# A 16-expert mixture in units of 64 slots, two side by side, with weights copied from a streamed ring

## What was changed

Sublayer 5 takes the form of sublayer 11. Its 1600 rows go to at most 40 units of 64 slots, 20 pairs. Tokens are stationary, 64 columns for each half, and the weights move, 512 columns at a time. The hidden rows are turned before the down product. Experts' weights come once each, in the order of the experts, into a ring of four places of 1.5 MB (the first four by plain transfers, the later ones by transfers that are skipped when the unit has the expert of the unit before). VectorE copies each unit's up part and down part from the ring to four places. The ring lies where the next sublayer's weights would go, so these are loaded after the last copy. The functions that were for sublayer 11 alone serve both, and sublayer 11's buffers move.

```diff
-    g = np.asarray(i["L1_ffn_experts_gate_up"]).reshape(16, 4, 128, 4, 128).transpose(0, 2, 3, 1, 4).reshape(16 * 128, 2048)
+    g = np.asarray(i["L1_ffn_experts_gate_up"]).reshape(16, 4, 128, 512).transpose(0, 2, 1, 3).reshape(16 * 128, 2048)
...
-        c.NO = (T * kk - kk) // 128
-        c.NT = E + c.NO
-        c.units = n == 11
-        if c.units:
-            c.NO, c.U = 0, 2 * (((T * kk - E) // 64 + E + 1) // 2)
-            c.NT = c.U // 2
+        c.U = 2 * (((T * kk - E) // 64 + E + 1) // 2)
+        c.NT = c.U // 2
...
-            c.R = 4
-            c.places = lambda: [(self.ar(12096, 3072), stored), (self.ar(0, 3072), [("choice", n, "gates")]),
-                                (self.ar(3072, 3072), [("indices", n), ("ends", n)]),
-                                (self.ar(21280, 3072), [("proj", "sdown", n, NB - 1)])]
+            c.YB = [self.ar(at, 2048) for at in (0, 2048, 12288, 14336)]
+            c.R, c.early, c.own = 4, (0, 1), ("up", "down")
+            c.LR = self.M[:, NB * (L + 384) + SLOT:NB * (L + 384) + SLOT + 4 * 3072]
+            ups = [self.ring[:, 0:2048], self.ar(4096, 2048), self.ar(6144, 2048), self.ar(12288, 2048)]
+            downs = [self.ar(at, 1024) for at in (14336, 15360, 21280, 22304)]
+            c.WU = [(ups[i], downs[i]) for i in (3, 0, 1, 2)]
...
-            stages = [("fetch", 0), ("fetch_w", 1), ("xturn", 2), ("xf", 2), ("up", 3), ("down", 4), ("give", 5)]
+            stages = [("xturn", 3), ("hturn", 6), ("place_up", 4), ("up", 5), ("place_down", 5), ("xf", 3), ("down", 6), ("give", 7), ("fetch", 0)]
...
-        self.turns([(P[:, 0:128], c.HI[:, i % 2, :])], 128, "turn", "h", c.n, i)
-
-    def up_units(self, c, i):
-        xf = v4(c.XF[:, i % 2, :])
+        self.turns([(P[:, 128 * f:128 * f + 128], c.HI[:, i % 2, 128 * f:128 * f + 128]) for f in range(c.nf)], 128, "turn", "h", c.n, i)
+
+    def up(self, c, i):
+        xf, w = v4(c.XF[:, i % 2, :]), 256 * c.nf
         P = self.take(("proj", "eup", c.n, i), ("eglu", c.n, i))
         self.wait_ge(self.at("xf", c.n, i))
         self.wait_ge(self.at("copied", c.n, 2 * i + 1))
         for k in range(4):
-            for a, w in enumerate(self.unit_weights(c, i)):
-                part = slice(64 * a, 64 * a + 64)
-                ins = self.e.matmul(P[part, 0:256], xf[:, k, part], w[:, 256 * k:256 * k + 256], start=k == 0, stop=k == 3)
+            for a in range(2):
+                part, up = slice(64 * a, 64 * a + 64), c.WU[(2 * i + a) % len(c.WU)][0]
+                ins = self.e.matmul(P[part, 0:w], xf[:, k, part], up[:, w * k:w * k + w], start=k == 0, stop=k == 3)
         ins.then_inc(*self.of("proj", "eup", c.n, i))
 
-    def down_units(self, c, i):
+    def down(self, c, i):
         P = self.take(("proj", "edown", c.n, i), ("y", c.n, i))
         self.wait_ge(self.at("ht", c.n, i))
-        for a, w in enumerate(self.unit_weights(c, i)):
-            part = slice(64 * a, 64 * a + 64)
-            ins = self.e.matmul(P[part, :], c.HT[:, i % 2, part], w[:, 1024:1536], start=True, stop=True)
+        if c.n == 5:
+            self.wait_ge(self.at("down_copied", c.n, 2 * i + 1))
+        for f in range(c.nf):
+            for a in range(2):
+                part, down = slice(64 * a, 64 * a + 64), c.WU[(2 * i + a) % len(c.WU)][1]
+                ins = self.e.matmul(P[part, :], c.HT[:, i % 2, 128 * f + 64 * a:128 * f + 64 * a + 64], down[:, 512 * f:512 * f + 512],
+                                    start=f == 0, stop=f == c.nf - 1)
         ins.then_inc(*self.of("proj", "edown", c.n, i))
-
-    def up(self, c, i):
-        if c.units:
-            return self.up_units(c, i)
-        w = c.places()[i % c.R][0][:, 0:1024 * c.nf].rearrange("p (m k c) -> p m k c", m=2 * c.nf, k=4)
-        xf = v4(c.XF[:, i % 2, :])
-        P = self.take(("proj", "eup", c.n, i), ("eglu", c.n, i))
-        self.wait_ge(self.at("xf", c.n, i))
-        self.wait_ge(self.at("got_w", c.n, i))
-        for m in range(2 * c.nf):
-            for k in range(4):
-                ins = self.e.matmul(P[:, 128 * m:128 * m + 128], w[:, m, k, :], xf[:, k, :], start=k == 0, stop=k == 3)
-        ins.then_inc(*self.of("proj", "eup", c.n, i))
-
-    def down(self, c, i):
-        if c.units:
-            return self.down_units(c, i)
-        w = c.places()[i % c.R][0][:, 1024 * c.nf:1536 * c.nf].rearrange("p (f n) -> p f n", f=c.nf)
-        P = self.take(("proj", "edown", c.n, i), ("y", c.n, i))
-        self.wait_ge(self.at("eglu", c.n, i))
-        self.chain(P[:, :], [(c.HI[:, i % 2, 128 * f:128 * f + 128], w[:, f, :]) for f in range(c.nf)], "proj", "edown", c.n, i)
...
+    def unit_columns(self, c, i):
 
         if i % 4 == 0:
             self.wait_ge(self.at("columns", c.n))
-            self.columns = self.load_columns(c.PL[:, 2 * i:min(2 * i + 8, c.U)], (c.R - 1) * 1536)
-        self.wait_ge(self.at("proj", "edown", c.n, i - 3) if i >= 3 else self.at("proj", "sdown", c.n, c.nb - 1))
+            self.columns[i // 4 % 2] = self.load_columns(c.PL[:, 2 * i:min(2 * i + 8, c.U)], (c.R - 1) * 1536 * c.nf)
         if i == 0:
-            for b in range(len(c.stored)):
-                self.wait_ge(self.at(*c.stored[b]))
+            for item in c.stored:
+                self.wait_ge(self.at(*item))
             self.wait_ge(self.at("gates_stored", c.n))
             self.wait_ge(self.at("indices", c.n))
+            self.wait_ge(self.at("proj", "sdown", c.n, c.nb - 1))
+
+    def place_units(self, c, i):
+
+
+        self.unit_columns(c, i)
+        if i >= 3:
+            self.wait_ge(self.at("proj", "edown", c.n, i - 3))
         for u in (2 * i, 2 * i + 1):
             self.wait_ge(self.at("got_w", c.n, u))
-            self.e.tensor_copy(c.WU[u % 6], c.LR[:, bass.ds(self.columns[u % 8], 1536)]).then_inc(*self.of("copied", c.n, u))
+            self.e.tensor_copy(c.whole[u % 6], c.LR[:, bass.ds(self.columns[i // 4 % 2][u % 8], 1536)]).then_inc(*self.of("copied", c.n, u))
+
+    def place_up(self, c, i):
+
+
+        self.unit_columns(c, i)
+        if i >= 2:
+            self.wait_ge(self.at("proj", "eup", c.n, i - 2))
+        for u in (2 * i, 2 * i + 1):
+            self.wait_ge(self.at("got_w", c.n, u))
+            self.e.tensor_copy(c.WU[u % 4][0], c.LR[:, bass.ds(self.columns[i // 4 % 2][u % 8], 2048)]).then_inc(*self.of("copied", c.n, u))
+
+    def place_down(self, c, i):
+
+        if i >= 2:
+            self.wait_ge(self.at("proj", "edown", c.n, i - 2))
+        for u in (2 * i, 2 * i + 1):
+            self.e.tensor_copy(c.WU[u % 4][1], c.LR[:, 2048:][:, bass.ds(self.columns[i // 4 % 2][u % 8], 1024)]).then_inc(
+                *self.of("down_copied", c.n, u))
...
-    def fetch_w(self, c, i):
-
-        n, (d, expert) = c.n, c.seq[i]
-        if expert is None and n == 5:
-            self.wait_ge(self.at("rows", n))
-            self.wait_ge(self.at("proj", "edown", n, i - c.R))
-            self.rows(c.places()[i % c.R][0], None, c.table, c.WI[:, d:d + 1], 128 * c.E - 1, "got_w", n, i)
...
-        last = self.k.load(c.pre, "up").index
-        slot_free = {(p.index + FIRST_SLOT) % RING: p.free for p in self.k.loads[last - RING + 1:last]}
-        for e in (4, 5, 6, 0, 1, 2, 3, 7):
-            if e in (4, 7):
-                self.wait_ge(self.at("x", 7 if e == 4 else 10, 1))
-            for s in {0: (2,), 1: (2, 3), 2: (3, 4), 3: (4,)}.get(e, ()):
-                self.wait_ge(self.at(*slot_free[s]))
-            self.dma(f"expert{e}", c.LR[:, 1536 * e:1536 * e + 1536], c.table[128 * e:128 * e + 128, :], "got_w", c.n, e)
+        w, ring = 1536 * c.nf, NB * (L + 384)
+        own = self.k.load(c.pre, "up").index
+        slot_free = {(p.index + FIRST_SLOT) % RING: p.free for p in self.k.loads[own - RING + len(c.own):own]}
+        base = 0 if c.n == 11 else ring + SLOT
+        for e in range(c.R):
+            if c.n == 11 and e in (0, 7):
+                self.wait_ge(self.at("x", 7 if e == 0 else 10, 1))
+            if c.n == 5 and e == 2:
+                self.wait_ge(self.at("proj", "sdown", c.n, c.nb - 1))
+                self.wait_ge(self.at("indices", c.n))
+                self.wait_ge(self.at("gates_stored", c.n))
+            if e in c.early:
+                at = base + w * e - ring
+                for s in range(max(at // SLOT, 0), (at + w - 1) // SLOT + 1 if at + w > 0 else 0):
+                    self.wait_ge(self.at(*slot_free[s]))
+            self.dma(f"expert{e}", c.LR[:, w * e:w * e + w], c.table[128 * e:128 * e + 128, :], "got_w", c.n, e)
...
-            self.wait_ge(self.at("copied", c.n, u - c.R))
+            self.wait_ge(self.at("down_copied" if c.n == 5 else "copied", c.n, u - c.R))
             first = self.e.value_load(c.WI[:, u:u + 1], min_val=0, max_val=2 ** 15)
-            column = (first & 128 * (c.R - 1)) * 12
-            self.further(c, u, c.LR[:, bass.ds(column, 1536)], first)
-
-    def experts(self, c):
-
-        R = c.R
-        if c.units:
```

(186 more changed lines are left out.)

2 lines of the change are left out of this document (removed).

## The computation

```python
scores = sigmoid(x @ gate_w)                                  # 800 x 16
_, selected = top_k(scores + expert_bias, 2)
top = take_along_axis(scores, selected, 1); top = top / (top.sum(-1) + 1e-20)
shared = silu(x @ shared_gate_w) * (x @ shared_up_w) @ shared_down_w
comb = zeros(T, 16).at[arange(T)[:, None], selected].add(top)
for e in range(16):                                           # each: 512 -> 2 x 256 -> 512
    g, u = split(x @ experts_gate_up[e], 2)
    routed += comb[:, e:e+1] * (silu(g) * u @ experts_down[e])
x = layernorm(x + shared + routed)
```

## Baseline

| what | value |
|---|---|
| median of 3 runs | 2850.73 us |
| the profiled execution, own time | 2851.76 us |
| its span | 2849.9 us |
| mean granted TensorE clock | 0.973 |
| TensorE busy | 2705.2 us (95%) |
| VectorE busy | 1661.5 us (58%) |
| ScalarE busy | 947.0 us (33%) |
| GpSimd busy | 614.4 us (22%) |
| 16-expert tiles, first to last gate-and-up product | 1248.00 to 1404.34 us |

### One profiled run, no edit

How to read it: one execution, slowest core, us unless ns; L and a number is a source line. 1 busy time by engine, 2 the same in 40 slices (tenths; PEclk the granted TensorE clock), 3 DMA queues, 4 the chain that set the end, 5 groups by cost and what they waited for, 6 DMA issues and landing times.

```text
span 2849.9 us, 37975 instructions
## 1 busy us (share of the span) xinstructions
PE 2705.2 (95%) x14338; PEld 1625.7 (57%) x14338; DVE 1661.5 (58%) x2990; ACT 947.0 (33%) x2525; POOL 614.4 (22%) x565
## 2 busy tenths in 40 slices
PE   8999998999899999999999889999999899899998
PEld 4555564555666666668755445555555556455547
DVE  4545564775755556621145776766644866766765
ACT  2321243211734334322236232332411634344441
POOL 0051122520200000024202222212000011266760
PEclk9999999999799999999999999999999999899998
DMA  4110112100011111158510001010110101298905
GB/s 186 45 60 22 60 54 80 39 34 1 25 43 37 52 40 41 40 204 317 169 48 25 19 19 37 15 37 34 45 45 8 62 24 49 75 340 280 326 19 208
DMA packets 54602, 232.59 MB, mean 82 GB/s; under 512 B 16650, under 2 KB 19210, under 8 KB 41684
## 3 DMA queue, kind: packets, MB, share of 16 engines
q1 hardware_dynamic: 31680, 177.91, 17.3%
q0 software_dynamic: 19328, 48.73, 4.9%
q10 hardware_dynamic: 3412, 3.53, 0.4%
HBM read 305.53 MB, written 34.01 MB: 119 GB/s over the span
## 4 chain that ended last, share of the span: by engine, by line
PE 76%; DVE 14%; ACT 4%; issue 2%; DMA 1%; DVEq 1%; POOL 1%; SPq 0%; ACTq 0%; POOLq 0%
PE P L1116 21%; PE P L1120 8%; PE P L1233 5%; PE P L1613 4%; PE P L1469 4%; PE P L1451 4%; PE P L1126 4%; PE P L1634 4%; PE P L1191 3%; PE P L1192 3%; PE P L1145 2%; PE P L1128 2%; ACT M L1804 1%; PE P L1621 1%; PE P L1442 1%
## 5 line engine op out<-in xcount | busy, mean ns | idle before, releaser
L1698 ACT ACTIVATE M<-P 128x400 f32<-128x400 f32 (+5 forms) x670 | 321.4, 495 | 584.1 <-PE P L1469 170.9
L1116 PE MATMUL P<-M 128*128 128x400 f32 (+2 forms) x936 | 364.4, 522 | 6.2 <-DVE M L2364 2.9
L1116 PE MATMUL P<-X,M 128*128 128x400 f32 x912 | 341.3, 511 | 11.6 <-DMA M<-weights 8.2
L1116 PEld LDWEIGHTS P<-X,M 128*128 128x128 f32 x912 | 173.5, 193 | 144.3 <-issue 16.9
L1116 PEld LDWEIGHTS P<-M 128*128 128x128 f32 (+1 forms) x936 | 176.6, 194 | 138.6 <-issue 20.2
L1126 PEld LDWEIGHTS P<-C,M 100*100 100x100 f32 (+4 forms) x1386 | 152.1, 144 | 130.0 <-issue 111.6
L1126 PE MATMUL P<-C,M 100*100 100x100 f32 (+4 forms) x1386 | 196.4, 265 | 16.5 <-DVE M L2330 6.3
L1898 ACT ACTIVATE M<-P,small 100x361 f32<-100x361 f32 x256 | 142.6, 561 | 140.6 <-DVE small L2449 140.6
L2728 DVE COPY M<-M 128x1536 f32 x164 | 153.0, 973 | 53.0 <-PE P L1613 23.3
L2916 POOL TENSOR_TENSOR M<-M 128x400 f32<-128x400 f32 x96 | 99.0, 1032 | 352.1 <-DVE M L2440 352.1
L1120 PE MATMUL P<-M 128*128 128x400 f32 (+3 forms) x374 | 169.7, 536 | 1.0 <-DVE M L2710 1.0
(11 more groups left out here) (346 smaller groups left out, 4528.9 us busy)
## 6 DMA issues: line engine op xcount, KB each, us to landing
M<-experts SPq DMA_DIRECT2D x164, 768.0 KB
M<-weights SPq DMA_DIRECT2D x60, 1024.0 KB, 4.9
M<-experts SPq DMA_DIRECT2D x16, 1536.0 KB
M<-outputs SPq DMA_DIRECT2D x12, 1024.0 KB
M<-weights SPq DMA_DIRECT2D x17, 640.0 KB, 3.9
M<-outputs SPq DMA_DIRECT2D x4, 768.0 KB
M<-weights SPq DMA_DIRECT2D x8, 256.0 KB, 4.4
C<-constants SPq DMA_DIRECT2D x1, 2022.5 KB, 16.3
```

The lines of the kernel that those rows point to most:

```text
L1116: self.e.matmul(out, a, b, start=i == 0, stop=False)
L1698: self.e.activation(out, in_, ACT.Copy).then_inc(*self.of(*item))
```

## Expected

The prediction took TensorE to bound the mixture before, and the order of loads and VectorE's copies to limit it after. Load waits 52, hidden 6, additions 3, TensorE's saving 38: 52 - 6 + 3 - 38, about 11 us slower, 2862 us, range 2836 to 2886.

## Measured

The edit cost 1.2% of the run time.

The kernel with the change took 2881.09 us (median of 4 runs, 2880.13 to 2889.64) against 2849.05 us before (median of 4 runs): 32.0 us slower, ratio 1.0119 with a 95% interval of 1.0098 to 1.0141. The profiled execution took 2880.13 us; its span is 2878.3 us, 28.4 us longer than the span of the one before. Executions of one kernel differ by some us among themselves, so what the two traces show adds up to 28.4 us and not to 32.0.

What follows compares the result with a forecast made beforehand.

Steps and rivals of the forecast that it cites:

- Twenty tiles at 6.1 us instead of 28 at 5.7 us: TensorE in the 16-expert mixture: 20 two-unit tiles at an estimated 6.1 us, 122 us, replace 28 at 5.73 us, 160 us.
- TensorE's share falls by 38 us: 16-expert mixture: TensorE's time for the tiles was to fall from 160 us to 122 us, about 38 us.
- an entry of 3 us is lost: The first copy, waiting for the shared expert, and the longer plan were to add about 3 us.
- One turn of load and in-order copies is 10.4 us: Issue, landing, up copy, gating and down copy were to take 10.4 us, against 6.1 us where no expert is new.
- 6.3 us taken from gathers and issue: Within the 10.4 us turn: 5.6 us for a 1.5 MB expert to land plus 0.7 us of issue.
- Twelve loads at 4.3 us each make 52 us: 16-expert mixture: each of twelve experts loaded at run time was to add 4.3 us of waiting, 52 us together.
- Some 6 us of that are hidden where TensorE has work left: Of the 52 us of load waits, 6 us were to be hidden behind TensorE's remaining work.
- The strongest way to the other side: Loads landing in about 4 us, or shared waits, leave some 20 us of stalls: 2835 us; chance of faster 0.28.

## Afterwards

### Why the direction was right and the size was wrong

The main cause of the measured 32 us: with the change, the load of each expert's weights is released only when VectorE has copied the down weights of two tiles back, and VectorE, which takes its work in order, then stands at the up copy that needs this load, ahead of the gating and the down copy that would release the next one. With those twelve loads skipped the tiles took 129.8 us, with them 188.7 us; the 58.9 us between are more than the 28.3 us that the change saves in them. With the down copy, and so the release, moved one step earlier, with the same bytes and nothing else changed, the tiles took 140.2 us and the kernel 2838.77 us, faster than before the change (ratio 0.9954, interval 0.9938 to 0.9971). The Trainium skill says in "PSUM — Partial Sum Buffer", section "Engine vs sequencer instructions", that VectorE's queue is strictly first in, first out; the trace agrees, with a 0.42 us gating that starts at 1313.59 us, behind two copies that waited 7.99 and 2.40 us for experts.

The prediction was 2862 us, 11 us slower than before, with 2881 us measured. A tile's time is counted here from the start of the tile before to its own start. Step by step:

- **Twenty tiles at 6.1 us instead of 28 at 5.7 us.** Right: 6.11 us from start to start in the tiles that neither waited for a load nor followed a wait, and 5.67 us in the last two. Two 64-slot units share TensorE's columns at no cost that the runs show.
- **TensorE's share falls by 38 us, and an entry of 3 us is lost.** Too good by about 7 us: with no loads at run time the tiles took 129.8 us against 158.1 us before, 28.3 us less, not 35. Twenty steps of 6.11 us are 122.2 us. The second tile started 4.5 us late, 10.64 us after the first; the third 1.7 us late, as the second's up products took 5.39 us instead of 3.65; and the last down product was done 8.37 us after the last up product had begun, 2.3 us over the normal step. The two last tiles gave 0.9 us back. At the second tile VectorE waited 3.84 and then 3.14 us for the third and the fourth load, which are issued together, only after the shared expert is done. The code has each of the first four units wait for the load of its own number, whichever expert the unit has. By the routing computed with the reference the first four experts get 131, 7, 11 and 259 rows, so 3, 1, 1 and 5 units, which fits the trace, where the first load at run time is that of the eleventh unit. So the second tile's units have the first and the second expert, whose loads the first tile had already waited for, and this wait is not for weights that the tile uses. A kernel without it was not tried.
- **One turn of load and in-order copies is 10.4 us.** Right in mechanism and nearly in size: 10.85 us in the tile shown, and 10.86 us on average over the six tiles with one new expert. Its parts were shifted: in the tile shown 8.1 us passed from the end of the down copies to the up copy that waited, instead of the 6.3 us taken from gathers and issue, but only one of the two up copies stood behind the wait.
- **Twelve loads at 4.3 us each make 52 us.** Right in sum: six tiles with one new expert ran 28.5 us over 6.11 us each, and three with two new experts 25.1 us, 53.6 us together.
- **Some 6 us of that are hidden where TensorE has work left.** This is the step that failed, with the gain above, which fell 6.7 us short. Nothing was hidden, and 5.2 us came on top: three tiles whose weights were there in time took 7.54 to 8.36 us, as each followed a tile that had waited. The up products of those tiles before them had begun after TensorE had stood still, at a granted clock of 0.50 in their first 0.9 us, which is the level of 1.2 GHz, and took 5.08 to 5.91 us instead of 3.65 us at 1.00, the level of 2.4 GHz. So the waits cost 53.6 + 5.2 us, the 58.9 us of the totals but for rounding, and not 46 us: 12.9 us more. The Trainium skill describes this in "TensorE: Matmul & The Clock Gate", section "HAM oscillation — how this bites in real kernels": waits for data between groups of matmuls bring the array back to half clock. The trace agrees for nine of the ten tiles that had waited for loads, where these products took 4.88 to 6.22 us; in the tenth they took 3.65 us. The mean granted clock over all tiles was 0.85, and 1.00 before the change.
- **The strongest way to the other side was that the loads land in about 4 us, or that two new experts often share one wait.** From release to the waiting copy 8.1 us passed. Three tiles did have two new experts. Such a tile cost 8.4 us and not 4.8, so sharing saved little: 4.2 us for each load instead of 4.8.

The sum as it came: 28.3 us gained on the tiles, 58.9 us lost to waits, 1.3 us lost behind the tiles and some 3 us given back in the last mixture, which is 28.9 us; the two traced executions differ by 28.4 us, the medians by 32.0 us. That the last mixture's gain comes from its moved buffers was not tried by itself.

### What to carry to other kernels

When weights pass through a ring and an engine copies them out, count the lead of a load in steps of the engine that both releases it and waits for it, not in buffers: four places here gave less than one step of lead, since the releasing copy stood directly ahead of the waiting one. Let the copy that frees a place run as early as its target allows, and keep waits for transfers out of the way of work that other engines need from the same in-order queue. A wait that stops TensorE can cost more than itself: in nine of ten tiles here the products after it ran in part at the lower clock, and in three places where the next tile had no wait of its own to cover this, it added 1.4 to 2.3 us.

Ask also whose weights a place holds. Each load here waits for the copy of the unit four earlier. By the routing computed with the reference the first load at run time, for the eleventh unit, goes to a place whose last user is the third unit, so the place was free two tiles before the seventh unit's copy released it. A release by expert instead of by unit was not tried.

### What the runs showed of the hardware that was not expected

Two loads of 1.5 MB at once did not take twice as long as one: in the two tiles whose copies were followed in the trace, the waiting copy began 8.1 us after the release with one new expert (1289.64 to 1297.72 us), and with two the second copy began 11.97 us after it (1300.48 to 1312.45 us). Halving the bytes of each load took 2.0 us for each load off the tiles, about a quarter of the 8.1 us.
